# Four batches of causal attention written out; the next norm and the next stage's first projections placed inside

### What is the reference?

```python
def _layernorm(x, axis=-1, eps=1e-05):
    m = jnp.mean(x, axis=axis, keepdims=True)
    v = jnp.var(x, axis=axis, keepdims=True)
    return (x - m) / jnp.sqrt(v + eps)

# fourth layer, its core
attn = jnp.einsum('bnih,bjh->bnij', q, k)
attn = jnp.where(causal, -jnp.finfo(attn.dtype).max, attn)
attn = jax.nn.softmax(attn, axis=-1)
out = jnp.einsum('bnij,bjd->bind', attn, v)
out = out @ w_proj.T + b_proj

# fifth layer
q_hk = (hidden_q @ Wq.T).reshape(Bv, Sv, H, K)
q_big = jnp.einsum('bshk,hkq->bshq', q_hk, w_kc_q)
q_big = _apply_rope(q_big, sin_q[None, :, None, :], cos_q[None, :, None, :])
kv_r = _apply_rope(kv_c, sin_k[None], cos_k[None])
q_r = jnp.einsum('bshq,hqr->bhsr', q_big, W_qr)
k_r = jnp.einsum('bld,hdr->bhlr', kv_r, W_kr)
scores = jnp.einsum('bhsr,bhlr->bhsl', q_r, k_r)
attn = jax.nn.softmax(scores, axis=-1)
...
x = _layernorm(x + _L1_attn_ref(x, ...), axis=-1)
x = _layernorm(x + _L1_xattn_ref(x, ctx_512, ...), axis=-1)
```

### What does the change do?

- All four batches of the fourth stage are written out; the loop over batches 1 and 2 is gone.
- The norm behind it is split. Tiles 0 to 7 are normalised in units 8 to 15 of the fourth stage; tiles 0 to 6 are transposed and split in units 9 to 15, tile 7 behind the last attention product; tiles 8 to 11 are normalised there too and transposed in the fifth stage's first unit; tiles 12 to 15 are normalised in that unit and transposed in the next two.
- The last four output products alternate between PSUM banks 2 and 1. Before, each used bank 2.
- The fifth stage's tables and first weights are loaded during the fourth stage, their split stands in its units 13 to 15, and the first keys and the first two query products stand behind the last attention product, ahead of the last four output products. The weights of two stages share memory for that, in a new layout.
- The fifth stage's later units are as before, and so is the amount of work in all.

```diff
...
@@ -1265,26 +1267,36 @@
             pool.wait_ge(d_rlo, 2)
             for m in range(1, KC):
                 pool_zero_d(pool, m)
-            for m in range(KC):
-                unit(0, m)
-                for tile in late_tiles(m):
-                    pool_bias(pool, 2, tile, bias_d[:, :])
-            with pool.Fori(1, B - 1) as b:
+            nc.gpsimd.memset(kr_hi[:, :, :, :], 0.0).then_inc(e_zeroed, 1)
+            nc.gpsimd.memset(kr_lo[:, :, :, :], 0.0).then_inc(e_zeroed, 1)
+            for b in range(B):
                 for m in range(KC):
                     unit(b, m)
-            for m in range(KC):
-                unit(B - 1, m)
+                    for tile in late_tiles(m) if b == 0 else ():
+                        pool_bias(pool, 2, tile, bias_d[:, :])
             low_out(B - 1, KC - 1)
         def late_tiles(m):
             return {2: (12, 13), 3: (14, 15)}.get(m, ())
+        def late_turns(unit):
+            if unit in (2, 3):
+                return [(2, 8 + 2 * unit, 2), (2, 9 + 2 * unit, 6)]
+            return [(3, unit - 9, 2)] if unit >= 9 else []
+        def lows_before(unit):
+            return 2 * NT + 3 * ST + sum(len(late_turns(earlier)) for earlier in range(unit))
+        OUT_LAST = (2, 1, 2, 1)
...
@@ -1403,11 +1413,14 @@
             def out(b, t):
                 pe.wait_ge(d_olo, KC * (b + 1))
-                if isinstance(b, int) and b >= B - 2 and (t >= 2 or b == B - 1):
+                if b == B - 1:
+                    if t != 1:
+                        pe.wait_ge(d_added, 1 + KC * b + max(t - 1, 0))
+                elif b == B - 2 and t >= 2:
                     pe.wait_ge(d_added, 1 + KC * b + t)
                 for k in range(KC):
-                    last = mm3(pe, banks[:, PROJECT, :], do_hi[:, b % 2, k, bass.ts(t, P)], do_lo[:, b % 2, k, bass.ts(t, P)],
-                               wd_hi[:, 1, k, :], wd_lo[:, 1, k, :], k == 0, k == KC - 1)
+                    last = mm3(pe, banks[:, OUT_LAST[t] if b == B - 1 else PROJECT, :], do_hi[:, b % 2, k, bass.ts(t, P)], do_lo[:, b % 2, k, bass.ts(t, P)],
+                               wo_hi[:, k, :], wo_lo[:, k, :], k == 0, k == KC - 1)
                 last.then_inc(d_out, 1)
...
@@ -1422,8 +1435,8 @@
             def unit(b, m):
                 u, first, final = KC * b + m, isinstance(b, int) and b == 0, isinstance(b, int) and b == B - 1
                 pe.wait_ge(d_rotd, rotated_before(b, m))
-                if not isinstance(b, int) or b or m == KC - 1:
-                    pe.wait_ge(ln_lo, 3 * NT - (ST // 2 if first else 0))
+                if u and late_turns(u - 1):
+                    pe.wait_ge(ln_lo, lows_before(u))
                 maxima(u)
                 coming = not (final and m >= 2)
                 if above(u, 1):
@@ -1447,14 +1460,17 @@
                         if m == 0:
                             pe.wait_ge(d_vd, b + 2)
                         tensor_swap(pe, cb, cm + 1)
-                    for tile in late_tiles(m) if first and i in (2, 6) else ():
-                        if i == 2 + 4 * (tile % 2):
-                            pe.wait_ge(d_sind, 5 * cb + cm + 2)
-                            tensor_turn(pe, 2, tile, SWAP, 1)
+                    for norm, tile, place in late_turns(u):
+                        if i == place:
+                            if coming:
+                                pe.wait_ge(d_sind, 5 * cb + cm + 2)
+                            tensor_turn(pe, norm, tile, SWAP, 1)
                     if i == 5 and m == 1 and not final:
                         tensor_project(pe, b + 1, 0)
                     if i == 6 and m == 1 and not final:
                         pe.wait_ge(d_rotd, rotated_before(b, m) + 1)
+                        if late_turns(u):
+                            pe.wait_ge(ln_lo, lows_before(u + 1))
                         tensor_swap(pe, b + 1, 0)
                 if above(b, 1):
                     out(b - 1, m)
@@ -1462,14 +1478,11 @@
             ready(0, 0)
             for i in range(10):
                 scores(0, 0, i)
-            for m in range(KC):
-                unit(0, m)
-            with pe.Fori(1, B - 1) as b:
+            for b in range(B):
                 for m in range(KC):
                     unit(b, m)
-            for m in range(KC):
-                unit(B - 1, m)
             attend(UNITS - 1)
+            tensor_e_first(pe)
             for t in range(ST):
                 out(B - 1, t)
...
@@ -1517,18 +1530,24 @@
                         divided(*last_unit_of(b, m))
                     if isinstance(b, int) and u == 1 and i == 1:
                         scalar_deviations(act, 2, slice(3 * ST, NT))
-                    for tile in late_tiles(m) if isinstance(b, int) and b == 0 and i in (3, 7) else ():
-                        if i == 3 + 4 * (tile % 2):
-                            scalar_high(act, 2, tile, SWAP)
+                    if u in (8, 12) and i == 1:
+                        scalar_deviations(act, 3, slice(u - 8, u - 4))
+                    for norm, tile, place in late_turns(u):
+                        if i == place + 1:
+                            scalar_high(act, norm, tile, SWAP)
+                    if u == 13 and i == 8:
+                        act.wait_ge(e_kvr, 1)
+                        nc.scalar.copy(kvr_hi[:, :, :], kvr[:, :, :]).then_inc(e_kbhi, 1)
+                    if u >= 14 and i in (4, 8):
+                        act.wait_ge(d_proj, 5 * B)
+                        scalar_item(act, 0, 2 * (u - 14) + i // 8)
             scalar_high_d(act, 0, 2)
-            for m in range(KC):
-                unit(0, m)
-            with act.Fori(1, B - 1) as b:
+            for b in range(B):
                 for m in range(KC):
                     unit(b, m)
-            for m in range(KC):
-                unit(B - 1, m)
+            scalar_deviations(act, 3, slice(2 * ST, 3 * ST))
...
@@ -1563,7 +1582,7 @@
                 tile = ST * b + t
                 vec.wait_ge(d_out, tile + 1)
                 vec.wait_ge(ln_bias, tile + 1)
-                nc.vector.scalar_tensor_tensor(out=resid[:, tile, :], in0=banks[:, PROJECT, :], scalar=1 / WS,
+                nc.vector.scalar_tensor_tensor(out=resid[:, tile, :], in0=banks[:, OUT_LAST[t] if b == B - 1 else PROJECT, :], scalar=1 / WS,
                                                in1=resid[:, tile, :], op0=ALU.mult, op1=ALU.add).then_inc(d_added, 1)
                 vec.wait_ge(d_added, 1 + tile + 1)
                 vector_stats(vec, step, tile)
@@ -1595,9 +1614,20 @@
                         vector_inverse(vec, step, 7, slice(3 * ST, NT))
                         for tile in range(3 * ST, NT):
                             vector_normal(2, tile)
-                    for tile in late_tiles(m) if isinstance(b, int) and b == 0 and i in (4, 8) else ():
-                        if i == 4 + 4 * (tile % 2):
-                            vector_low(vec, 2, tile, SWAP)
+                    for norm, tile, place in late_turns(u):
+                        if i == place + 2:
+                            vector_low(vec, norm, tile, SWAP)
+                    if u >= 8 and i == 5:
+                        if u in (8, 12):
+                            vector_inverse(vec, step, 8 + (u - 8) // ST, slice(u - 8, u - 4))
+                        vector_normal(3, u - 8)
+                    if u == 13 and i == 6:
+                        vector_e_keys(vec, step)
+                    if u == 14 and i == 1:
+                        vec.wait_ge(e_kbhi, 1)
+                        nc.vector.tensor_tensor(kvr_lo[:, :, :], kvr[:, :, :], kvr_hi[:, :, :], ALU.subtract).then_inc(e_kblo, 1)
+                    if u >= 14 and i in (6, 9):
+                        vector_item(vec, 0, 2 * (u - 14) + i // 9)
                     if i == 7 and keys_too:
                         vector_turn(vec, b + 1, 0)
                 if above(b, 1):
@@ -1608,16 +1638,17 @@
             vec.wait_ge(w_d, 7)
             for i in range(10):
                 maxima(0, i)
-            for m in range(KC):
-                unit(0, m)
-            with step.loop(1, B - 1, KC * 4 + ST * 2) as b:
+            for b in range(B):
                 for m in range(KC):
                     unit(b, m)
-            for m in range(KC):
-                unit(B - 1, m)
+            vector_inverse(vec, step, 10, slice(2 * ST, 3 * ST))
+            for tile in range(2 * ST, 3 * ST):
+                vector_normal(3, tile)
             for j in range(4):
                 invert(UNITS - 1, j)
             divide(UNITS - 1)
+            vector_low(vec, 3, 7, SWAP)
+            vector_e_first(vec)
             for t in range(ST):
                 added(B - 1, t)
...
-        def sync_e(sp):
-            sp.wait_ge(w_d, 4)
-            sp.wait_ge(d_proj, 1)
+        def sync_e_first(sp):
+            sp.wait_ge(c_lo, STEPS)
```

(176 more changed lines are left out.)

21 lines of the change are left out of this document (7 added, 14 removed).

### Where does the old version spend its time?

How to read it: one execution, slowest core, us unless ns; L and a number is a source line. 1 busy time by engine, 2 the same in 40 slices (tenths; PEclk the granted TensorE clock), 3 DMA queues, 4 the chain that set the end, 5 groups by cost and what they waited for, 6 DMA issues and landing times.

```text
span 2233.5 us, 31800 instructions
## 1 busy us (share of the span) xinstructions
PE 1875.6 (84%) x10980; PEld 938.7 (42%) x10980; DVE 1468.7 (66%) x2349; ACT 774.9 (35%) x1187; POOL 611.9 (27%) x419
## 2 busy tenths in 40 slices
PE   7998676669899997899997699999999588569970
PEld 3443343334344443455554344444444244335540
DVE  5558776768774434566664699999999644453328
ACT  3333345443223232544543322222222321423431
POOL 3200000018993013222320033333333000224433
PEclk9999888879999998999999899999999799669995
DMA  7322011122440000000001100000000202423324
GB/s 275 114 75 81 1 38 63 60 76 99 175 171 29 1 1 16 20 17 22 19 19 52 30 24 18 23 23 23 18 23 23 69 29 94 166 72 108 116 98 184
DMA packets 51589, 143.28 MB, mean 64 GB/s; under 512 B 8031, under 2 KB 15071, under 8 KB 47264
## 3 DMA queue, kind: packets, MB, share of 16 engines
q1 hardware_dynamic: 45248, 123.28, 16.0%
q0 software_dynamic: 6240, 18.62, 2.6%
HBM read 106.22 MB, written 31.20 MB: 62 GB/s over the span
## 4 chain that ended last, share of the span: by engine, by line
PE 48%; issue 24%; DVE 15%; POOL 6%; ACT 4%; DMA 2%; DVEq 0%; POOLq 0%; SPq 0%; ACTq 0%
PE banks L119 9%; PE banks L121 8%; PE banks L120 8%; POOL e_p L1743 6%; PE banks L951 4%; PE banks L949 4%; PE banks L1399 3%; PE banks L961 2%; PE banks L963 2%; DVE resid L151 1%; DVE bn_raw L140 1%; DVE ch_lo L1039 1%; PE banks L1365 1%; PE banks L1294 1%; DVE d_nmax L1545 1%
## 5 line engine op out<-in xcount | busy, mean ns | idle before, releaser
L1743 POOL TENSOR_TENSOR e_p<-e_p,e_t 128x512 f32<-128x512 f32 x128 | 161.5, 1273 | 364.3 <-DVE e_t L1991 363.7
L949 PE MATMUL banks<-xT_hi,wc 128*128 128x512 f16 x512 | 194.3, 379 | 2.9 <-DVE c_hid L1034 1.9
L951 PE MATMUL banks<-xT_lo,wc 128*128 128x512 f16 x512 | 194.2, 379 | 0.0
L1983 DVE TENSOR_TENSOR e_p<-banks,e_cos 128x512 f32<-128x512 f32 x192 | 131.2, 683 | 15.7 <-PE banks L121 15.7
L1991 DVE TENSOR_TENSOR e_t<-banks,e_sin 128x512 f32<-128x512 f32 x192 | 131.1, 683 | 0.0
L1545 DVE TENSOR_REDUCE d_nmax<-banks 128x1 f32<-128x384 f32 (+1 forms) x192 | 87.9, 503 | 45.6 <-PE banks L1367 45.4
L505 POOL TENSOR_SCALAR raw<-raw 128x2048 f32<-128x2048 f32 (+2 forms) x8 | 28.8, 3604 | 318.7 <-DMA raw<-wd 281.0
L1039 DVE TENSOR_TENSOR ch_lo<-c_hid,ch_hi 128x512 f16<-128x512 f32 x64 | 84.0, 1312 | 43.8 <-ACT ch_hi L1005 43.8
L1034 DVE SCALAR_TENSOR_TENSOR c_hid<-banks,tern,c_silu 128x512 f32<-128x512 f32 x64 | 47.8, 746 | 97.2 <-PE banks L951 93.7
L1491 ACT ACTIVATE d_prob<-banks 128x512 f32<-128x512 f32 x160 | 92.8, 598 | 34.4 <-PE banks L1381 31.2
L961 PE MATMUL banks<-wc,ch_hi 128*128 128x512 f16 x256 | 97.2, 380 | 5.8 <-DVE ch_lo L1039 3.5
(11 more groups left out here) (381 smaller groups left out, 4984.3 us busy)
## 6 DMA issues: line engine op xcount, KB each, us to landing
raw<-wc SPq DMA_DIRECT2D x24, 1024.0 KB, 4.8
e_raw<-we SPq DMA_DIRECT2D x48, 320.0 KB, 2.9
p_raw<-wf SPq DMA_DIRECT2D x16, 768.0 KB, 5.6
wsplit<-p_cut SPq DMA_DIRECT2D x16, 768.0 KB, 4.0
f_w<-wsplit SPq DMA_DIRECT2D x16, 768.0 KB, 6.3
f_back<-ybuf SPq DMA_DIRECT2D x8, 1024.0 KB, 13.2
xT_raw<-xT SPq DMA_DIRECT2D x4, 1024.0 KB, 16.5
wa_raw<-wa SPq DMA_DIRECT2D x4, 1024.0 KB, 10.5
```

The source lines that it names most:

```text
L949: nc.tensor.matmul(banks[:, w, :], wc[:, KC * w + k, bass.ts(e, P)], xT_hi[:, k, bass.ts(b, S)], start=k == 0, stop=False)
L951: last = nc.tensor.matmul(banks[:, w, :], wc[:, KC * w + k, bass.ts(e, P)], xT_lo[:, k, bass.ts(b, S)], start=False, stop=k == KC - 1)
L1743: nc.gpsimd.tensor_tensor(e_p[:, a, c, :], e_p[:, a, c, :], e_t2[:, c, :], ALU.add)\
L1983: nc.vector.tensor_tensor(e_p[:, a, c, :], banks[:, c, :], e_cos[:, c, :], ALU.mult).then_inc(e_rot, 1)
```

### How fast was the old version?

| | us |
|---|---|
| time, median of 3 (lowest to highest) | 2230.38 (2227.3 to 2234.76) |
| the profiled execution's own time | 2235.34 |
| its span in the trace | 2233.5 |
| PE busy | 1875.6 (84%) |
| DVE busy | 1468.7 (66%) |
| ACT busy | 774.9 (35%) |
| POOL busy | 611.9 (27%) |

### What was predicted before the run?

No engine is full between the fourth stage's last attention product and the fifth stage's first big product; the path goes from engine to engine. 37 us saved − 5 − 7 = 25 us, giving 2205 us, range 2193 to 2219 us.

### Did it help?

The kernel now needs 1.0% less time.

The changed kernel takes 2209.64 us against 2231.97 us, a ratio of 0.9898 with a 95% interval of 0.9881 to 0.9914: 22.3 us faster. Its profiled execution has a span of 2208.0 us.

What follows compares the result with a forecast made beforehand.

Steps and rivals of the forecast that it cites:

- The forecast for it was 21 us: Between the fourth stage's last attention product and the fifth stage's first big product: 58.5 us becomes 21 us, 37 us saved.
- the keys and queries at 7.2 us: Behind the last attention product: keys and two queries fill the 6.2 us wait for the attention output; they took 7.2 us before.
- tile 7's transposition and what waits behind it at 3 us: Behind the last attention product: tile 7's transposition stands ahead of the attention output's split on ScalarE, may add about 3 us.
- the output products at 13 us at most: Fourth stage's end: 48 matmuls at 0.27 us each, 13 us at most, with alternate banks hiding the additions.
- the last addition at 1 us: Behind the last output product: the one remaining addition costs about 1 us.
- the inserted transpositions and square roots: Inside the fourth stage: seven transpositions, 4.6 us of PE, with some delay for square roots among exponentials; 5 us lost.
- The forecast charged 7 us: Fifth stage's first units: eight transpositions, 5.3 us of PE, and 7.6 us of splits and normalisations on DVE; 7 us lost.
- The way to a slower end: Units 8 to 15: broken alternation costs 6 us each, 48 against 37 us, giving 2248 us; chance of slower 0.04.

### Why was the prediction right?

**The main cause.** The kernel became 22.3 us faster (2231.97 to 2209.64 us) because the chain between the fourth stage's last attention product and the fifth stage's first big product (`big`, the queries times `w_kc_q`) shrank from 58.5 to 21.5 us. Before, the output products, the additions, a norm of 16 tiles, the splitting of the next weights and the first keys and queries followed one another there, and no engine was full: TensorE was busy 32.7 us of it and VectorE 34.6 us. The window of the kernel before (busy time of PE, weight loads, DVE, ACT, POOL, then clock, DMA share, GB/s):

```profile
1211.14:1269.62 58.48, 32.74 (x140) 16.73 (x141) 34.59 (x65) 15.96 (x27) 2.09 (x3) 0.80 0.08 23
```

With the norm put back at that place, and the queries behind it, the stretch was 45.7 us. The forecast for it was 21 us; it measured 21.5 us. The forecast's own terms do not add to 21: the keys and queries at 7.2 us, tile 7's transposition and what waits behind it at 3 us, the output products at 13 us at most and the last addition at 1 us make 24.2 us. Measured were 5.5 us (27 matmuls at the full clock, where the forecast took a partly low one), 3.0 us (0.6 of transposition, 2.4 of waiting for the attention output), 12.1 us (without a wait between the products, on alternate banks) and 1.0 us. So each step was seen rightly, but that the total is right to 0.5 us is in part luck. The clock has a share in it: it was 0.50 at the start of the output products, behind the wait; in three experiments where it stayed at 1.00 these products took 10.5 us and the stretch 20.0 to 20.1 us.

The runs split the gain into three parts that add up to 22.5 us: the batches written out alone, 5.4 us (2232.17 to 2226.78 us); weights and keys early and two banks on top, 10.5 us (to 2216.28 us); the norm and the first queries inside on top, 6.6 us (to 2209.64 us). What the two banks give alone was not run; in the trace with the norm put back, the wait for weights and keys had fallen from 9.8 to 1.4 us.

**The fourth stage: under-sized.** The forecast took 5 us for the inserted transpositions and square roots. Units 8 to 15 of the stage's 16 units, which hold the inserted work, took 172.4 us in the changed kernel and 154.0 us with the batches written out and nothing inserted: 18.4 us. The forecast priced the transpositions by their own 0.66 us and left out what the order of waits makes of them. What TensorE waited for in these eight units says where the rest went, first in the changed kernel (who waits, for whom, us in total, times, longest):

```profile
PE banks L1375 <- DVE d_nmax L1564: 8.1, 13, 2.5
PE banks L1389 <- ACT d_prob L1504: 6.5, 8, 2.6
PE banks L175 <- DVE d_t L1335: 3.7, 5, 0.8
PE banks L1375 <- DVE d_nmax L1560: 0.8, 3, 0.3
```

and then with the batches written out alone:

```profile
PE banks L1365 <- DVE d_nmax L1545: 4.9, 7, 2.4
PE banks L1365 <- DVE d_nmax L1541: 2.4, 5, 0.5
PE banks L1379 <- ACT d_prob L1491: 1.4, 4, 0.5
```

The exponentials (`d_prob`) delay TensorE 5.1 us more. Most of that lies in the two units with a square root (2.7 us of such waits in unit 8 and 1.6 us in unit 12 of the changed kernel), each with a table load of 1.28 us before it and another behind it. With the square roots as plain copies, and ScalarE's copies of the transposed tiles cut to a sixteenth, the 2.62 us wait in unit 8 was gone and the unit 2.0 us shorter; in unit 12 the wait was gone too, but VectorE's maxima came later there, and the unit was only 0.2 us shorter. The Trainium skill gives 1283 ns for such a load in "ScalarE: Activation LUTs", section "What ACT_TABLE_LOAD costs", and the trace agrees. A drain of 1380 ns that this section adds to each switch does not show: load, square root and load took 2.90 us from 1057.04 us to the next exponential at 1059.94 us.

The transposition's wait for VectorE's product `d_t`, which frees the bank, is new and takes 3.7 us in five units. With the transposition one place later, three of these units were shorter by just this wait, about 0.8 us each. It could have been foreseen: the kernel before transposes four tiles of an earlier norm in units 2 and 3, and the two that stand at the same place of their unit wait 0.85 and 0.72 us for `d_t`, as its PE timeline shows for one of them (the other two, four places later, wait 0.24 us for something else).

```profile
936.33 0.66 PE L175 MATMUL banks<-ident,resid 128*128 128x128 f32 x4 [0.85 <-DVE d_t L1323]
```

VectorE's maxima (`d_nmax`) delay TensorE 1.6 us more (8.9 against 7.3 us). The rest is TensorE's own time. By the windows of these units it was busy 151.6 us in the changed kernel and 143.8 us with the batches written out alone; of these 7.8 us the six transpositions of units 9 to 14 are 6 × 0.66 = 4.0 us, and 1.9 us stand in unit 15, whose granted clock was 0.89 against 1.00; where the last 1.9 us come from was not traced. VectorE's own share is small: with its inserted work for the norm cut to a sixteenth or less, the units at equal clock were 2.8 us shorter. The fifth stage's key tables and weight splits in units 13 to 15 were not run alone; with the norm put back and these left in, units 8 to 15 took 157.1 us, so 3.1 us is what they cost without the norm, 2.2 us of it in unit 13.

**Writing the loop out: left out.** The forecast gave it no term, and it gained 5.4 us. In the loop, 48 matmuls of only 32 columns took 2.6 us instead of 1.2, in each of two passes; register operations stand between them there (16 of 46 ns and 16 of 32 ns), which are the likely cause. In the first pass the granted clock also fell from 1.00 to 0.50 behind them, and the unit lost 3.7 us, in the second 2.1 us.

**The fifth stage: over-sized.** The forecast charged 7 us because both TensorE and VectorE were full 30 to 50 us behind the first big product. The way from the first big product to the fourth unit's scores grew from 57.6 to 60.1 us, by 2.5 us. VectorE was fuller in the window taken for a price (19.54 of 20 us) than in the 20 us ahead of it (15.27 us). Over the whole way VectorE had 6.2 us of room before and took up 6.8 us of work, as the windows show, first before, then after (columns as above):

```profile
1269.62:1327.20 57.58, 55.33 (x288) 24.98 (x287) 51.37 (x84) 16.21 (x28) 20.11 (x16) 1.00 0.08 23
1243.88:1303.99 60.11, 58.77 (x321) 28.66 (x321) 58.17 (x99) 19.78 (x36) 20.14 (x16) 1.00 0.08 22
```

And the transpositions come in pairs of tiles there: the product behind two tiles starts 0.87 us after the first of them starts, where the forecast took 0.66 us for each tile. Four pairs are 3.5 us instead of 5.3, TensorE's busy time grew by 3.4 us, and 0.9 us of that came out of its idle time.

The total was right (2205 us forecast, 2209.64 us measured) in part by luck, since these errors partly cancel: 18.4 us instead of 5 in the inserted units, against 5.8 us of units 4 and 8 with the loop gone and 4.5 us in the fifth stage that were not lost.

**The way to a slower end.** The forecast named one: inserted work that breaks the alternation of the three engines and costs 6 us in each of units 8 to 15. They lost 2.3 us each on average against the loop-free kernel (18.4 / 8), too little to take back 37 us.

### What carries over to other kernels?

A stretch in which several engines work one behind the other is the place to empty: here 58.5 us became 21.5 us. But what is moved into a tight alternation of three engines costs more than its own time, here 15.3 of the 24.2 us that the norm had saved; price it by the waits that an earlier insertion of the same kind already shows in the trace, and look at a change of function tables and at a bank that another engine has yet to free. Put the inserted work one place behind the release that it needs: here that shortened three units by about 0.8 us each, though the whole kernel's gain from it is not shown.

### What was not expected of the hardware?

A loop with its register operations cost TensorE nothing visible among matmuls of 512 columns at the full clock (0.22 us from one to the next in either kernel) and more than doubled the time of a row of 32-column matmuls (2.6 us against 1.2 us), though TensorE counts as busy 1.96 of 2 us there; the granted clock fell to 0.50 (1.2 GHz) behind this row in one pass of two.

Less work on one engine can lengthen another's: with ScalarE's copies cut, GpSimd's subtraction began 0.06 us before VectorE's normalisation instead of 0.25 us behind it, and the normalisation took 1.37 us instead of 0.54. The Trainium skill, "SBUF — State Buffer", section "Who interferes with whom", says that VectorE and GpSimd share a pair of ports as an exclusive lock, and that, when VectorE runs in a mode that uses both of its ports, the one that issues first keeps the pair for its whole instruction. The trace agrees for the normalisation that came second: it ended 0.27 us behind GpSimd's subtraction (1108.37 against 1108.10 us). That the normalisation runs in such a mode is not shown here, and in the other order GpSimd's subtraction, begun 0.29 us before the normalisation ended, became only 0.14 us longer.

The granted clock dipped in different units of the profiled runs of nearly equal kernels (unit 15 at 0.89 or 1.00, units 8, 12 and 13 at 0.93 or 1.00), at 1.1 to 1.7 us of TensorE's busy time each for the same work. Differences of single units were therefore read only where the clock was the same.
